# Attention and a mixture of experts on one core: feed-forward lagged by one group, routing moved into the first stage, row transfers alternated with quarter steps of the weight split

## The chip, the cores and the metric

The kernel runs on one core of one Trainium2 chip. The metric is the device time of one launch in microseconds, the median of several runs; lower is better.

## The reference

The input x has 4 batches of 1024 tokens with 128 features, in fp32. The output is x plus causal attention plus a feed-forward part, both taken from the normalised rows xn:

```
xn     = layernorm(x)
q, k   = xn @ w_q, xn @ w_k                       # 64 columns each
attn   = softmax(causal(q @ k.T / 8)) @ (xn @ w_v1 @ w_v2)
logits = xn @ w_router.T                          # 16 experts, the largest one is taken
s      = sigmoid(largest logit)
gate, up = split((s * xn) @ gate_up_proj[e])      # 128 -> 2 x 256
expert = (up * silu(gate)) @ down_proj[e]         # 256 -> 128
shared = (silu(xn @ w_gate.T) * (xn @ w_up.T)) @ w_down.T
out    = x + attn + shared + expert
```

## The kernel before

Tokens lie in 32 tiles of 128 rows; four tiles make a group (8 groups), two groups a batch. The products that need precision are done as three fp32r products of high and low parts, so `xt` (the transposed rows) is split into `xth` and `xtl`, and each expert's weights `we_raw` into `weh` (ACT) and `wel` (the low parts; experts 8 to 15 on POOL, 0 to 7 on DVE). Each engine has its own instruction stream, written by hand; semaphores join them.

**First stage** (`phase_a`, `step(b, more)` of each engine: batch 0 and 3 written out, 1 and 2 in a loop). For each group: `normalize` (DVE writes `xn`), `transpose_x` (TensorE), `keep_xt` (ACT copies and rounds), `xt_lo` (DVE), `project_x` (values and router logits, then q and k), `gate_up` in two halves and `down` (the shared feed-forward part), with `gate`, `hidden` and `add_shared` on ACT and DVE. The down product of a group follows its own gate and up within a step. `top_logit`, `score_tanh`, `to_score` and `choose` make the score and the one-hot choice; POOL raises the variance to the power -1/2 (`rsqrt`) and writes rows multiplied by their score (`scaled_rows`).

**Routing.** After the first stage DVE scans the one-hots (`sum_tiles`), TensorE counts (`rank`), DVE turns the counts into places (`place_experts`, `place_tokens`). POOL then sends the 32 row tiles to their slots in DRAM (`scratch`) by indirect transfers, at most four in flight (`FLY`), and after them computes its eight `wel`. SP loads rows back, two tiles (one pair) at a time, when all 32 have landed.

**Attention** (`phase_c`). For each batch and tile: scores into `big`, `row_max` (DVE), `exp` (ACT), `transposes` of the probabilities and `keep_pt`, `weigh` into `acc`. `first_half(b, first)` with `first` true also holds the routing steps. The q and k rows are reloaded per batch (`load_raw`) and split (`split_q_hi`, `split_q_lo`, `split_k`). Batches 0, 1 and half of 2 stand before the experts, the rest behind them (`phase_e`).

**Experts** (`phase_d`, 24 pairs of row tiles). TensorE in step p: gate and up of pair p, down of p-2, transpose of the hidden part of p-1, transpose of the rows of p+2. ACT and DVE split the rows (`rows_hi`, `rows_lo`), form `esg` (SiLU) and `eh` (the product) and copy; POOL scatters the results into `y_rows`. The first step needs all 16 `wel`, the down weights and the table of experts.

## Time and profile before

| what | us |
|---|---|
| median of 3 runs | 243.8 |
| lowest and highest | 241.42 and 246.7 |
| profiled execution, its own time | 243.56 |
| span of its instructions | 241.7 |
| TensorE busy | 212.3 (88%) |
| DVE busy | 154.2 (64%) |
| ACT busy | 122.3 (51%) |
| POOL busy | 118.1 (49%) |

The profile is of one execution. Its span runs from the first to the last instruction. The engines are PE (TensorE; PEld is its weight loads), DVE (VectorE), ACT (ScalarE), POOL (GpSimd) and SP (SyncE, whose queue starts transfers). Line numbers are those of the kernel. Matmuls overlap, so a busy share of 1 is not the peak.

### The profile page before, as it was taken

The numbers are of one execution on the slowest core, as the hardware profiler recorded it, in microseconds if no ns is written. First come the engines' busy times: TensorE is split into PE (matmuls) and PEld (weight loads), VectorE is DVE, ScalarE is ACT, GpSimd is POOL, SyncE is SP. The second block draws the span as 40 slices with busy tenths as digits, with TensorE's granted clock in tenths as the row PEclk, the third lists the DMA queues.
The fourth block names the chain that finished last, engine by engine and source line by source line (L and its number), as shares of the span: only waits on it lengthen the run. The fifth ranks groups of instructions, "written<-read, shape, count | busy, mean of one in ns | idle before, by whom it ended". The sixth has DMA issues, their size and how long they took to land.

```text
span 241.7 us, 4994 instructions
## 1 busy us (share of the span) xinstructions
PE 212.3 (88%) x1411; PEld 185.2 (77%) x1413; DVE 154.2 (64%) x373; ACT 122.3 (51%) x281; POOL 118.1 (49%) x134
## 2 busy tenths in 40 slices
PE   4598998989957599999993599999999999899993
PEld 4587896978835488988982388998998998798792
DVE  3948688786687855669669745885655656404511
ACT  2365576555851466675765034443433433555741
POOL 1706033060110577757799006676666666735910
PEclk9889999999998799999999599999999999999999
DMA  6999999960002511461361112233233221008931
GB/s 170 374 377 322 168 169 134 307 162 12 1 0 56 150 46 55 96 177 47 75 178 44 37 40 67 76 88 85 84 96 88 67 83 35 0 3 248 310 95 43
DMA packets 30003, 28.19 MB, mean 117 GB/s; under 512 B 2563, under 2 KB 27146, under 8 KB 29344
## 3 DMA queue, kind: packets, MB, share of 16 engines
q1 hardware_dynamic: 27456, 23.72, 39.6%
q0 software_dynamic: 2528, 4.22, 5.7%
q8 instruction: 11, 0.18, 0.3%
q14 instruction: 8, 0.07, 0.1%
HBM read 14.25 MB, written 10.46 MB: 102 GB/s over the span
## 4 chain that ended last, share of the span: by engine, by line
PE 74%; DVE 10%; issue 6%; DMA 3%; ACT 3%; POOL 2%; SPq 0%; DVEq 0%; POOLq 0%; ACTq 0%
PE acc L1116 13%; PE acc L1197 9%; PE big L977 7%; PE big L979 6%; PE mid L1100 6%; PE big L978 6%; PE acc L1024 5%; PE mid L1186 4%; PE big L1087 4%; PE big L1084 4%; DMA ws_raw<-w_small 3%; PE mid L1067 2%; DVE wel L720 2%; DVE xn L496 2%; PE mid L1002 2%
## 5 line engine op out<-in xcount | busy, mean ns | idle before, releaser
L436 POOL DMA_INDIRECT y_rows<-y,ids x47 | 46.2, 984 | 35.2 <-ACT y L945 17.6
L426 POOL DMA_INDIRECT scratch<-rows,slot x32 | 32.1, 1004 | 22.3 <-DVE slot L654 11.6
L1116 PE MATMUL acc<-vr_all,pt 128*128 128x128 f32 x288 | 40.2, 277 | 0.5 <-ACT pt L888 0.3
L677 DVE TENSOR_REDUCE negmax<-big 128x1 f32<-128x128 f32 (+7 forms) x32 | 23.9, 754 | 22.5 <-PE big L1087 22.4
L1116 PEld LDWEIGHTS acc<-vr_all,pt 128*128 128x128 f32 x288 | 36.6, 191 | 1.8 <-issue 1.3
L881 ACT ACTIVATE prob<-big,negmax 128x128 f32<-128x128 f32 (+7 forms) x32 | 23.8, 742 | 21.4 <-DVE negmax L677 21.3
L761 DVE COPY eht<-mid 128x512 f32<-128x512 f32 (+1 forms) x24 | 16.3, 680 | 26.0 <-PE mid L1186 25.9
L888 ACT COPY pt<-mid 128x512 f32<-128x512 f32 (+3 forms) x48 | 22.8, 476 | 14.1 <-PE mid L1100 13.5
L945 ACT COPY y<-acc 128x256 f32<-128x256 f32 (+1 forms) x24 | 8.8, 368 | 40.4 <-PE acc L1197 40.4
L400 POOL TENSOR_TENSOR rows<-xn,score 128x512 f32<-128x512 f32 (+1 forms) x8 | 8.5, 1068 | 40.0 <-DVE score L527 40.0
L1197 PEld LDWEIGHTS acc<-wed,eht 128*128 128x128 f32 x188 | 24.5, 191 | 3.9 <-issue 1.9
L1197 PE MATMUL acc<-wed,eht 128*128 x188 | 25.1, 276 | 1.2 <-DVE eht L761 1.2
L1100 PE MATMUL mid<-identf,prob 128*128 128x128 f32 x144 | 24.2, 280 | 0.9 <-ACT prob L881 0.9
L1084 PE MATMUL big<-k_hi,q_hl 128*128 128x512 f32 (+3 forms) x48 | 19.8, 412 | 4.5 <-ACT prob L881 4.2
L977 PE MATMUL big<-weh,xeh 128*128 x47 | 21.2, 450 | 0.7 <-issue 0.7
L1087 PE MATMUL big<-k_lo,q_hl 128*128 128x512 f32 (+3 forms) x48 | 19.6, 413 | 0.0
L979 PE MATMUL big<-weh,xel 128*128 x47 | 19.1, 406 | 0.0
L978 PE MATMUL big<-wel,xeh 128*128 x47 | 19.0, 404 | 0.0
L1100 PEld LDWEIGHTS mid<-identf,prob 128*128 128x128 f32 x144 | 17.6, 145 | 1.8 <-ACT prob L881 1.5
L766 DVE TENSOR_TENSOR eh<-esg,big 128x512 f32<-128x512 f32 (+1 forms) x24 | 16.0, 667 | 2.9 <-ACT esg L950 2.9
L1024 PEld LDWEIGHTS acc<-ws_raw,h 128*128 128x128 f32 x128 | 15.8, 200 | 2.3 <-issue 2.2
L1024 PE MATMUL acc<-ws_raw,h 128*128 128x128 f32 x128 | 16.7, 286 | 0.4
(122 smaller groups left out, 444.9 us busy)
## 6 DMA issues: line engine op xcount, KB each, us to landing
we_raw<-w_gate_up SPq DMA_DIRECT2D x4, 1024.0 KB, 12.4
scratch<-blank SPq DMA_DIRECT2D x1, 3096.0 KB, 29.3
xe<-scratch SPq DMA_DIRECT2D x24, 129.0 KB, 2.2
wed<-w_down SPq DMA_DIRECT2D x1, 2048.0 KB, 37.2
q_raw<-qk_all SPq DMA_DIRECT2D x8, 256.0 KB, 4.9
k_raw<-qk_all SPq DMA_DIRECT2D x8, 256.0 KB, 5.3
expert_out<-y_rows SPq DMA_DIRECT2D x8, 256.0 KB, 5.0
out<-res SPq DMA_DIRECT2D x8, 256.0 KB, 3.9
```

The costliest lines, as they stand in the source:

```text
L426: pool.indirect_dma_start(scratch, bass.IndirectOffsetOnAxis(ap=slot[:, t:t + 1], axis=0), rows[:, t, :], None).then_inc(row_sent[t % FLY] ...
L436: pool.indirect_dma_start(y_rows, bass.IndirectOffsetOnAxis(ap=ids[:, t:t + 1], axis=0), y[p % NY][:, t % 2, :], None, bounds_check=NT * P ...
L677: dve.tensor_reduce(negmax[:, i:i + 1], big[i % 2][:, 0:(i + 1) * P], AX.X, ALU.max, negate=True).then_inc(max_ready, 1)
L977: pe.matmul(dst, wh, mh, start=True, stop=False)
L978: pe.matmul(dst, wh, ml, start=False, stop=False)
L979: return pe.matmul(dst, wl, mh, start=False, stop=True)
L1024: last = pe.matmul(acc[u][:, cols], h[c][:, cols], ws_raw[:, DOWN0 + c * P:DOWN0 + (c + 1) * P], start=c == 0, stop=c == FC - 1)
L1084: pe.matmul(dst, q, k_hi[:, k0:k1], start=True, stop=False)
L1087: last = pe.matmul(dst, q, k_lo[:, k0:k1], start=False, stop=True)
L1100: last = pe.transpose(mid[n % 2][:, r * P:(r + 1) * P], prob[g * GT + r][:, kb * P:(kb + 1) * P], identf[:, :])
L1116: last = pe.matmul(acc[g][:, cols], pt[n % 2][:, cols], v, start=kb == 0 and r == 0, stop=True, skip_group_check=True)
L1197: last = pe.matmul(acc[q][:, v * P:(v + 1) * P], eht[q][:, v, c, :], flat(wed[:, bass.ds(e[v], 1), c * P:(c + 1) * P]), start=c == 0, stop ...
```

## The change

The feed-forward part of a group runs one group later: in step g TensorE projects group g, does the down product of g-2 and gate and up of g-1. `xth` and `xtl` get a third buffer. All loops of the first stage are written out. Normalised rows are written straight into `rows`, unscaled, with the score in an added column (a row has 130 numbers, 520 bytes, in place of 129), and POOL's `scaled_rows` is gone. The score is applied in the experts' stage: SiLU takes it as its scale, one tile at a time, and the product with `up` takes it as its scalar, one tile at a time; ACT copies the two scores of a pair into `slot_score` first. The count of tokens per expert, the scan (in halves) and `place_experts` move into the end of the first stage; `rank` adds the experts' starts and a large constant at the chosen expert by two further matmuls, so that `place_tokens` is one reduction and one small step. `name_experts` comes after the batch's last row maximum. The 12 extra transposes (`warm_up`) in the first attention half go. POOL alternates each row transfer with a quarter (128 columns) of a `wel`. `weh` is made three experts at a time from step 2 on.

The diff, cut to its core:

```
+            def weights_lo(e, part):
+                cols = slice(part * FE // 2, (part + 1) * FE // 2)
                 pool.wait_ge(weh_ready, e + 1)
-                pool.tensor_tensor(flat(wel[:, bass.ds(e, 1), :]), flat(we_raw[:, bass.ds(e, 1), :]),
-                                   flat(weh[:, bass.ds(e, 1), :]).bitcast(F32), ALU.subtract
-                                   ).then_inc(wel_ready, 1)
-
-            def step(b, more):
-                scaled_rows(b, 0)
-                if more:
-                    for u in range(2):
-                        rsqrt(b + 1, u)
-                scaled_rows(b, 1)
-
-            phase_a(pool, step)
-
+                last = pool.tensor_tensor(flat(wel[:, e:e + 1, cols]), flat(we_raw[:, e:e + 1, cols]),
+                                          flat(weh[:, e:e + 1, cols]).bitcast(F32), ALU.subtract)
+                if part == PARTS - 1:
+                    last.then_inc(wel_ready, 1)
+
+            for b in range(1, B):
+                for u in range(2):
+                    rsqrt(b, u)
...
+            pool.wait_ge(score_ready, NG)
             for t in range(NT):
                 if t >= FLY:
                     pool.wait_ge(row_sent[t % FLY], 16 * (t // FLY))
                 pool.indirect_dma_start(scratch, bass.IndirectOffsetOnAxis(ap=slot[:, t:t + 1], axis=0),
                                         rows[:, t, :], None).then_inc(row_sent[t % FLY], 16)
-
-            for e in range(ON_DVE, NE):
-                weights_lo(e)
+                weights_lo(ON_DVE + t // PARTS, t % PARTS)
...
+            dve.wait_ge(x_loaded[1], 16)
+            statistics(1, range(BT // 2))
+            xt_lo(1)
+            top_logit(0)
+            statistics(1, range(BT // 2, BT))
+            for part in (statistics_2, statistics_3, statistics_4, statistics_5):
+                part(1)
+            hidden(0, 0)
+            top_logit(1)
+            normalize(2)
+            to_score(0)
+            choose(0, 0)
+            xt_lo(2)
+            hidden(0, 1)
+            to_score(1)
+            choose(0, 1)
+            dve.wait_ge(x_loaded[2], 16)
+            statistics(2, range(BT // 2))
+
+            def step(g):
+                b, u = g // 2, g % 2
+                if g > 2:
+                    hidden(g - 2, 1)
+                top_logit(g)
+                if g + 1 < NG:
+                    normalize(g + 1)
+                if u == 0:
+                    choose(b - 1, 2)
+                    if b + 1 < B:
+                        statistics(b + 1, range(BT // 2, BT))
+                    add_shared(g - 2)
+                    if b + 1 < B:
+                        for part in (statistics_2, statistics_3, statistics_4, statistics_5):
+                            part(b + 1)
+                    to_score(g)
+                    choose(b - 1, 3)
+                    if g == NG - 2:
+                        split_k(0, 0)
+                    hidden(g - 1, 0)
+                    xt_lo(g + 1)
+                    if g == NG - 2:
+                        split_q_lo(0, 0)
+                elif g < NG - 1:
+                    choose(b, 0)
+                    add_shared(g - 2)
+                    to_score(g)
+                    hidden(g - 1, 0)
+                    choose(b, 1)
+                    xt_lo(g + 1)
+                    if b + 2 < B:
+                        dve.wait_ge(x_loaded[b + 2], 16)
+                        statistics(b + 2, range(BT // 2))
...
+                dve.tensor_reduce(rt_slots[:, :], mid[0][:, :].rearrange("p (e t) -> p t e", t=NT), AX.X,
+                                  ALU.max).then_inc(ranks_used, 1)
                 dve.wait_ge(ranks_used, 1)
-                dve.tensor_tensor(rt_slots[:, :, :], rt_slots[:, :, :], onehot[:, :, :], ALU.mult
-                                  ).then_inc(slots_step, 1)
-                dve.wait_ge(slots_step, 1)
-                dve.tensor_reduce(slot[:, :], rt_slots[:, :, :].rearrange("p e t -> p t e"), AX.X, ALU.max
-                                  ).then_inc(slots_ready, 1)
...
+            for g in range(2, NG):
+                step(g)
+            choose(B - 1, 0)
+            choose(B - 1, 1)
+            add_shared(NG - 3)
+            choose(B - 1, 2)
+            choose(B - 1, 3)
+            sum_tiles(0)
+            hidden(NG - 2, 0)
+            sum_tiles(1)
+            hidden(NG - 2, 1)
+            to_score(NG - 1)
+            hidden(NG - 1, 0)
+            place_experts()
+            hidden(NG - 1, 1)
+            add_shared(NG - 2)
...
                         row_max(b, i)
                         if i == 1:
+                            place_tokens()
                             split_k(0, 1)
                             split_q_lo(0, 1)
-                            add_shared(B - 1, 1)
-                            place_experts()
-                            place_tokens()
-                        if i == 3:
-                            name_experts()
+                        if i == 2:
+                            add_shared(NG - 1)
                 row_max(b, BT - 2)
                 row_max(b, BT - 1)
+                if first:
+                    name_experts()
...
-                    dve.tensor_tensor(eh[q][:, 0:n, :], esg[q][:, 0:n, :],
-                                      big[q][:, :].rearrange("p (v f) -> p v f", v=2)[:, 0:n, FE:2 * FE],
-                                      ALU.mult).then_inc(eh_ready, 1)
+                    for v in range(n):
+                        last = dve.scalar_tensor_tensor(out=eh[q][:, v, :], in0=esg[q][:, v, :],
+                                                        scalar=slot_score[:, m, v:v + 1],
+                                                        in1=big[q][:, v * GC + FE:(v + 1) * GC], op0=ALU.mult,
+                                                        op1=ALU.mult)
+                    last.then_inc(eh_ready, 1)
...
+                gate(g - 1, 0)
+                if g + 1 < NG:
+                    keep_xt(g + 1)
+                else:
+                    split_q_hi(0, 1)
+                gate(g - 1, 1)
...
+            load_table(ACT.Exp)
...
-                    act.activation(esg[q][:, 0:n, :], big[q][:, :].rearrange("p (v f) -> p v f", v=2)[:, 0:n, 0:FE],
-                                   ACT.Silu).then_inc(esg_ready, 1)
+                    act.wait_ge(scores_kept, p + 1)
+                    for v in range(n):
+                        last = act.activation(esg[q][:, v, :], big[q][:, v * GC:v * GC + FE], ACT.Silu,
+                                              scale=slot_score[:, m, v:v + 1])
+                    last.then_inc(esg_ready, 1)
                 if live(p + 2, loop):
-                    rows_hi(p + 2, q)
-
-            def rows_hi(p, q):
+                    rows_hi(p + 2, q, (m + 2) % NY)
+
+            def rows_hi(p, q, m):
                 act.wait_ge(xet_done, p + 1)
                 n = used(p)
                 act.copy(flat(xeh[q][:, 0:n, :]), mid[0][:, 0:n * P]).then_inc(xeh_ready, 1)
+                if not isinstance(p, int) or p >= 3:
+                    act.wait_ge(eh_ready, p - 2)
+                act.copy(slot_score[:, m, :], xe[q][:, :, SCORE]).then_inc(scores_kept, 1)
...
+            transpose_x(0)
+            transpose_x(1)
+            warm_up(6)
             pe.wait_ge(v12_kept, 1)
+            project_x(0)
+            gate_up(0, 0)
+            project_x(1)
+            transpose_x(2)
+            gate_up(0, 1)
+            for g in range(2, NG):
+                project_x(g)
+                down(g - 2)
+                gate_up(g - 1, 0)
+                if g + 1 < NG:
+                    transpose_x(g + 1)
+                gate_up(g - 1, 1)
+
+            def count():
+                pe.wait_ge(const_made, CONSTS)
+                pe.wait_ge(tiles_summed, 2)
+                pe.wait_ge(qk_kept[1], FIRST + B)
+                pe.matmul(mid[1][:, 0:NE], onesb[:, :], upto_tile[:, :, NT - 1], start=True, stop=True
+                          ).then_inc(counted, 1)
 
             def rank():
+                pe.wait_ge(starts_step, 4)
                 pe.wait_ge(vr_kept[1], FIRST + 2 * B)
                 pe.matmul(mid[0][:, :], before[:, :], flat(onehot[:, :, :]), start=True, stop=False)
+                pe.matmul(mid[0][:, :], onesb[:, :], flat(upto_tile[:, :, :]), start=False, stop=False)
+                pe.matmul(mid[0][:, :], chosen[:, :], flat(onehot[:, :, :]), start=False, stop=False)
+                pe.matmul(mid[0][:, :], per_row[:, :], spread(starts_b[:, :], NT), start=False, stop=True
                           ).then_inc(ranked, 1)
+
+            gate_up(NG - 1, 0)
+            count()
+            gate_up(NG - 1, 1)
+            down(NG - 2)
+            rank()
...
-                    if first and n == GT - 1:
-                        weigh(b, n)
-                        warm_up(12)
+                    if not (b == B - 2 and n == GT - 1):
                         transposes(b, n + 1)
-                    else:
-                        if not (b == B - 2 and n == GT - 1):
-                            transposes(b, n + 1)
-                        weigh(b, n)
+                    weigh(b, n)
```

`normalize` and `transpose_x` read and write `rows[:, g * GT + t, 0:P]` in place of `xn[u][:, t, :]`. The constants `PARTS = 4`, `XB = 3` and `CHOSEN = float(1 << 20)` are new; `weights_lo` of DVE is unchanged.

## Rows read from the trace of the kernel before

**Rows 1.** The page: TensorE's granted clock in 40 slices of 6.04 us.

```profile
PEclk9889999999998799999999599999999999999999
```

**Rows 2.** Windows: length, busy us (instructions) of PE, PEld, DVE, ACT, POOL, clock, DMA, GB/s.

```profile
24.00:39.00 15.00, 14.26 (x88) 11.89 (x87) 12.09 (x40) 9.45 (x21) 4.10 (x4) 1.00 1.29 160
...
69.00:82.00 13.00, 6.28 (x35) 4.96 (x36) 10.67 (x21) 4.57 (x11) 1.56 (x2) 0.85 0.36 84
126.00:140.00 14.00, 7.07 (x38) 5.61 (x37) 11.29 (x18) 4.67 (x10) 6.89 (x6) 0.76 0.16 38
...
150.00:160.00 10.00, 10.00 (x73) 9.20 (x72) 8.03 (x18) 4.45 (x12) 7.08 (x7) 1.00 0.28 80
```

**Rows 3.** Timeline of TensorE, first stage: start, length, operation, [idle before it and releaser].

```profile
25.07 0.90 PE L1002 MATMUL mid<-ws_raw,xt 128*128 128x144 f32 x6
...
38.50 0.33 PE L994 MATMUL acc<-identf,xn 128*128 128x128 f32 x1 [0.65 <-DVE xn L496]
...
40.07 0.90 PE L1002 MATMUL mid<-ws_raw,xt 128*128 128x144 f32 x6
...
47.15 0.90 PE L1002 MATMUL mid<-ws_raw,xt 128*128 128x144 f32 x6
...
48.90 1.95 PE L1024 MATMUL acc<-ws_raw,h 128*128 128x128 f32 x16
```

**Rows 4.** Timeline, start of the first stage: POOL's power step and the last transpose of group 2.

```profile
20.27 2.00 POOL L368 TENSOR_TENSOR ln<-ln,minus_half 128x4 f32<-128x4 f32 x2 [1.01 <-DVE ln L488]
...
23.51 0.33 PE L994 MATMUL acc<-identf,xn 128*128 128x128 f32 x1 [0.65 <-DVE xn L496]
```

**Rows 5.** Timeline around the routing.

```profile
68.90 0.30 PE L1084 MATMUL big<-k_hi,q_hl 128*128 128x128 f32 x1 [0.24 <-DVE h L509]
...
71.70 0.19 PE L1058 MATMUL mid<-upto_tile,onesb 128*128 128x16 bf16 x1 [2.31 <-DVE upto_tile L629]
...
76.53 0.17 DVE L637 TENSOR_SCALAR rt_small<-mid 128x16 f32<-128x16 f32 x1
...
78.83 1.01 DVE L654 TENSOR_REDUCE slot<-rt_slots 128x32 uint32<-128x512 f32 x1
...
80.14 1.20 POOL L426 DMA_INDIRECT scratch<-rows,slot  x1 [11.55 <-DVE slot L654]
...
81.15 0.47 PE L1084 MATMUL big<-k_hi,q_hl 128*128 128x512 f32 x1 [4.19 <-ACT prob L881]
```

**Rows 6.** POOL's row transfers: busy us, mean ns | idle before; and the last one.

```profile
L426 POOL DMA_INDIRECT scratch<-rows,slot x32 | 32.1, 1004 | 22.3 <-DVE slot L654 11.6 <-issue 8.8 <-DMA scratch<-rows,slot 1.9
...
122.05 0.96 POOL L426 DMA_INDIRECT scratch<-rows,slot  x1 [0.30 <-issue]
```

**Rows 7.** Timeline ahead of the experts, and DVE's low parts (ns min/median/max).

```profile
123.03 9.86 POOL L405 TENSOR_TENSOR wel<-we_raw,weh 128x512 fp32r<-128x512 f32 x8
...
126.91 15.00 SPq L320 DMA_DIRECT2D xe<-scratch  x5
...
L720 DVE TENSOR_TENSOR wel<-we_raw,weh x8: 677/682/5519, 109.3 to 134.6; 128x512 fp32r<-128x512 f32 x8
...
129.28 0.41 PE L1067 MATMUL mid<-identf,xe 128*128 128x128 f32 x2 [0.90 <-ACT pt L888]
...
136.60 0.79 PE L977 MATMUL big<-weh,xeh 128*128 x1 [0.22 <-issue]
```

**Rows 8.** Timeline of one expert step, then ACT's groups by shape between 140 and 205 us.

```profile
168.69 0.38 PE L1067 MATMUL mid<-identf,xe 128*128 128x128 f32 x2
...
170.18 0.42 DVE L775 TENSOR_TENSOR xel<-mid,xeh 128x256 fp32r<-128x256 f32 x1
...
171.62 0.38 PE L1067 MATMUL mid<-identf,xe 128*128 128x128 f32 x2
...
L950 ACT ACTIVATE esg<-big 128x512 f32<-128x512 f32 x23 | 13.9, 604 | 3.6 <-PE big L979 3.6
L958 ACT CAST xeh<-mid 128x256 fp32r<-128x256 f32 x22 | 8.3, 379 | 0.1
```

More of the change, by code:

```diff
@@ L50, in build @@
     NP = NS // 2
-    ROW = P + 1
+    ID, SCORE, ROW = P, P + 1, P + 2
     VR = P + NE
@@ L121, in build @@
         ids = sb("ids", [P, NS], U32)
-        blank = sb("blank", [P, ROW])
-        xe = [sb(f"xe{q}", [P, 2, ROW]) for q in range(2)]
+        slot_score = sb("slot_score", [P, NY, 2])
+        blank = nc.alloc_sbuf_tensor_at("blank", [P, ROW], F32, offset=top[0])
+        xe0 = sb("xe0", [P, 2, ROW])
+        (rt_slots, rt_small), rt_end = overlay(top[0], [("rt_slots", [P, NT], F32), ("rt_small", [P, 3, NE], F32)])
+        xe = [xe0, sb("xe1", [P, 2, ROW])]
+        assert rt_end <= top[0]
         q_raw = sb("q_raw", [P, S])
@@ L134, in build @@
         wsl = sb("wsl", [P, DOWN0 - QK0], F32R)
-        a, a_end = overlay(top[0], [(f"xn{u}", [P, GT, P], F32) for u in range(2)]
-                           + [(f"xth{u}", [P, GC], F32R) for u in range(2)]
-                           + [(f"xtl{u}", [P, GC], F32R) for u in range(2)]
+        a, a_end = overlay(top[0], [(f"xth{n}", [P, GC], F32R) for n in range(XB)]
+                           + [(f"xtl{n}", [P, GC], F32R) for n in range(XB)]
                            + [(f"sg{c}", [P, GC], F32) for c in range(FC)]
@@ L222, in repeat @@
             return ap[:, None, :].to_broadcast([ap.shape[0], n, ap.shape[1]])
-        def phase_a(eng, step):
-            step(0, True)
-            with eng.Fori(1, B - 1) as b:
-                step(b, True)
-            step(B - 1, False)
         def phase_c(first_half, second_half):
@@ L623, in split_k, with sum_tiles @@
                                   ).then_inc(k_lo_ready, 1)
-            phase_a(dve, step)
-            def sum_tiles():
+            def sum_tiles(part):
                 dve.wait_ge(onehot_ready, B)
-                dve.tensor_tensor_scan(flat(upto_tile[:, :, :]), flat(same_expert[:, :, :]), flat(onehot[:, :, :]),
+                e = slice(part * NE // 2, (part + 1) * NE // 2)
+                dve.tensor_tensor_scan(flat(upto_tile[:, e, :]), flat(same_expert[:, e, :]), flat(onehot[:, e, :]),
                                        0.0, ALU.mult, ALU.add).then_inc(tiles_summed, 1)
-            padded, ends, starts, rounded = (rt_small[:, n, :] for n in range(4))
+            padded, ends, rounded = (rt_small[:, n, :] for n in range(3))
             def place_experts():
-                dve.wait_ge(ranked, 1)
+                dve.wait_ge(counted, 1)
                 dve.tensor_scalar(rounded, mid[1][:, 0:NE], (P - 1) / 2, ROUND, ALU.add, ALU.add
@@ L756, in step @@
                 loop = r is not None
+                m = (r + 2) % NY if loop else p % NY
                 if live(p - 1, loop):
@@ L793, in _, with keep_xt @@
         def _(act):
-            def keep_xt(b, u):
+            def keep_xt(g):
+                b, u = g // 2, g % 2
                 act.wait_ge(xt_done[u], FIRST + b + 1)
-                if not (isinstance(b, int) and b == 0 and u == 0):
+                if g:
                     act.wait_ge(vr_done[1 - u], b + u)
@@ L870, in _ @@
             act.copy(ws_raw[:, V10:V10 + P], mid[1][:, 0:P]).then_inc(v12_kept, 1)
-            keep_xt(0, 0)
-            phase_a(act, step)
+            keep_xt(0)
+            keep_logits(0)
+            keep_xt(1)
+            keep_qk(0)
+            score_tanh(0)
+            keep_logits(1)
+            gate(0, 0)
+            keep_qk(1)
+            score_tanh(1)
+            keep_xt(2)
+            gate(0, 1)
+            for g in range(2, NG):
+                step(g)
+            for c in range(FC):
+                gate(NG - 1, c)
+            load_table(ACT.Exp)
             def exp(b, i):
@@ L938, in step @@
                 loop = r is not None
+                m = (r + 2) % NY if loop else p % NY
                 if live(p - 2, loop):
@@ L1027, in down @@
                 last.then_inc(ffn_done, 1)
-            def step(b, more):
-                project_x(b, 0)
-                if not (isinstance(b, int) and b == 0):
-                    down(b - 1, 1)
-                gate_up(b, 0, 0)
-                transpose_x(b, 1)
-                gate_up(b, 0, 1)
-                project_x(b, 1)
-                down(b, 0)
-                gate_up(b, 1, 0)
-                if more:
-                    transpose_x(b + 1, 0)
-                gate_up(b, 1, 1)
             pe.wait_ge(const_made, 2)
```

256 lines of the change are left out of this document (100 added, 156 removed).

## Prediction

> **What bounds the kernel now.** I read the slices of the page first, then a table of windows, then the timeline of each window in which TensorE is not full. The granted clock dips at the start and twice later [rows 1]: at 72 to 85 us and at 133 to 139 us. The windows say the same: in a normal stretch TensorE is busy 14.26 of 15 us (projections) or 10.00 of 10 (experts), but only 6.28 of 13 us between 69 and 82, and 7.07 of 14 between 126 and 140 [rows 2]. So the program is TensorE work with two holes: the routing hole and the hole ahead of the experts. Between and behind them TensorE sets the pace. The expert loop repeats every 2.93 us (168.69 to 171.62) with TensorE full [rows 8], so nothing there moves unless another engine grows past it. All sums below are against the profiled execution: span 241.7, its own time 243.56, so 1.9 lie around the span; the median of the three runs is 243.8, the same within 0.1%, and I keep 243.6.
>
> **First stage, order of the feed-forward.** A batch of two groups takes 15.00 us (25.07 to 40.07); the first of the next two takes 7.08 (40.07 to 47.15), so the other of a pair takes 7.9. The 0.9 between them is where TensorE waits on the normalised tile, 0.65 at 38.50, with a slow patch around it [rows 3]. The change normalises a full group earlier and takes POOL's row scaling away, so that wait goes. I put a steady group at 6.95, a little under the 7.08: DVE is busy 12.1 of 15 us [rows 2], and the squeezed stage asks some 87% of it (12.1 of 13.9), so I give no more. Six groups at 7.5 become six at 6.95: 3.4 saved. Against it stand two losses. At the start TensorE now transposes group 2 ahead of the second half of group 0's gate and up, and group 2's normalised rows need all of batch 1's statistics. Before, POOL's power step for them began at 20.27 and the fourth transpose ran at 23.51 [rows 4]; the new order lets that step begin near 18.4 and the transposes end near 21, but 4.5 us of matmuls that stood before them (half of gate and up of group 0, half of group 1, one down) now stand behind: 21 + 4.5 = 25.5 against 23.8, a loss of 1.7. Lagging a group also leaves more behind the last projection. A group's 7.08 is a projection of 1.75 (47.15 to 48.90), a down of about 1.8, some 0.6 of transposes and wait, and so 2.95 of gate and up [rows 3]. The last projection now starts after half a gate and up from 21, at 22.5 + 5 x 6.95 = 57.3; from there one projection, two downs and two gate and ups with two waits of 0.1 make 11.4, so everything but the last down is through at 68.7. Before, that point was 68.9 [rows 5]. So the reordering alone gives about 0.2 us, from +2 (a group at 7.3) to -1.5 (at 6.7).
>
> **Routing hole.** Before: TensorE starts attention scores at 68.90, waits 2.31 for the scan of one-hots, then waits 4.19 more until 81.15, because DVE places experts and tokens (76.53 to 79.84) ahead of the third row maximum; the first row transfer starts at 80.14 [rows 5]. After: count and scan lie beside gate and up. Placing the experts stands behind the hidden product of the last group, which itself waits for the down at 68.7, so it ends near 68.7 + 0.65 + 0.85 = 70.2 and TensorE waits about 1.5. Four wide matmuls for the ranks (0.9), then two scores, and DVE does two row maxima and the new token placement: one 1.01 reduction and one small step in place of two 0.69 steps and the reduction [rows 5]. Slots are ready near 74.0, the first row transfer starts at 74.3: 5.8 earlier. DVE then still has 1.6 of splits and the third maximum (0.5) before its exponential (0.7) releases the scores that came at 81.15: now near 77.0. The attention is thus 4.1 earlier. The 12 warm-up transposes that go stood inside an exponential's wait, so they are worth nothing; their cover gone, a clock dip could cost some 0.5.
>
> **Row transfers and POOL.** Before: 32 transfers start 42.0 us apart in total (80.14 to 122.05: 1.35 each, of which 1.00 is busy and 0.30 idle at issue), then eight subtractions back to back in 9.86, 1.23 each [rows 6, 7]. Now each transfer is followed by a quarter subtraction. A quarter of 1.23 is 0.31; I take 0.40 for a fixed part. What nothing here shows is whether the 0.30 of issue still stands open behind a subtraction or runs beneath it. The subtraction itself follows the last transfer with no gap (122.05 + 0.96 = 123.01, then 123.03) [rows 6, 7], so the 0.30 is work ahead of a transfer, not behind one, and the sequencer is free while a subtraction runs. I take it as hidden: 1.00 + 0.40 + 0.06 = 1.46 a pair. Ends: 1.35 (nothing but the present pitch) and 1.76 (all added). At 1.46 the last transfer starts at 74.3 + 31 x 1.46 = 119.6, ends 120.6, lands about 2.8 later (3.9 before, when the last q and k loads were in its way), and a 2.2 us load puts rows in place at 125.8. TensorE wants them at 129.28 - 4.1 = 125.2 [rows 7]. So 0.6 is lost, and every 0.1 on the pitch above that costs 3.1 us.
>
> [...]
>
> **Hole ahead of the experts.** Before, rows were there at 129.28, but DVE's first low part, started at 127.92, took 5.52 us (median 0.68): it stood until POOL's eight subtractions were over at 132.9, and the first expert matmul came at 136.60 [rows 7]. Spread out, a quarter can hold DVE at most 0.4. Then four low parts take 2.5 from 127.9, rows split and transpose again, and the matmuls start near 131.8 in old time: 4.8 gained. The clock stood at half (1.2 of 2.4 GHz) from 133 to 139 us [rows 1], behind TensorE's wait, so some 2.7 us of the first expert matmuls ran at half rate: 1.4 more. The Trainium skill's "SBUF - State Buffer" (section "SBUF: two separate sides") says that two-input DVE work and a POOL operation hold a shared port pair exclusively. By that rule a quarter also waits for DVE's two-input steps, some 20 in this stage; at half of 0.69 each that would be 7 us more on POOL and about as much on the result, which is inside the bounds below. The trace agrees on the exclusion (5.52), but transfers among such steps were stretched only to 1.5 at most.
>
> **Experts.** Added per step of two tiles: the activation is split in two (2 x 0.38 for 0.60), a small copy on ACT (0.2), the product in two (0.15 more on DVE). The split row is ready at 170.60 and wanted at 171.62 [rows 8], so some 1.0 of cover hides 0.3. If it did not hide, 23 x 0.3 = 7 us would show. I charge 0.5 for the tail and the 520-byte rows. No work leaves this stage.
>
> **Sum.** 243.6 - 4.1 - 4.8 - 1.4 + 0.6 + 0.5 = 234.4; with a little for DVE held by the quarters I say **235**.
>
> **Rivals.** (1) *POOL's transfers become the late one.* The 0.30 stays open, pitch 1.76: last start 74.3 + 54.6 = 128.9, rows in place at 135.1 after end, landing and load, first expert matmul near 137 with the clock down again: nothing gained, 243. For it: every transfer in the trace has the 0.30 before it. Against it: the clean step from transfer to subtraction. (2) *POOL's pitch slower still*: quarters held by DVE's two-input steps on top of the open 0.30. At 1.92 or more the rows come 5 us later than in (1) and the kernel is slower than before: 248.5. It decides from a pitch of 1.92. (3) *The first stage pays*: DVE at 87% gives groups of 6.7 and no start-up loss, 232, or of 7.3, 237.
>
> **How the numbers follow.** Forecast 0.60 (own range 231.5 to 239, from the first stage's ends and a pitch of 1.40 to 1.55); rival 1 0.28 (240 to 246); rival 2 0.07; better than the forecast's range 0.05, through rival 3. The range goes into rival 1 and leaves out its upper end and rival 2: 231 to 244.5. The three runs before span 2.2%, so about 2% is what can be told from no change. Faster by over 2% (under 238.9) takes nearly all of the forecast and the better case, 0.63; same 0.30; slower 0.07.
>
> **What would show it.** Right: first row transfer at 73 to 76 us; 32 transfers at a pitch of 1.40 to 1.55; DVE's low parts all under 1.2; first expert matmul at 127 to 129 with no long wait of TensorE before it; expert step still 2.93 to 2.98. Wrong: a pitch over 1.6 with TensorE waiting for the row load, which is rival 1; an expert step over 3.0; or last projection later than 59, which is the first stage losing what it should give. The prediction fails most easily on the pitch.

## Result and the profile after

The changed kernel takes 248.85 us (median of 10 runs, 246.89 to 250.12) beside 243.72 for the kernel before: ratio 1.0229, 95% interval 1.0184 to 1.0274. It is slower, where I had forecast 235 and a range up to 244.5. That it is slower is clear of the interval; that it is slower by over 2% is not.

The profiled execution spans 246.8 us, 5.1 more than before. The page gives the clock by slices of 6.17 us, where [rows 1] had one dip at the start and two later:

```profile
PEclk9797999999999797999997599999999999999998
```

There are five now: two in the first 25 us, at 80 to 86, at 93 to 99, and at 130 to 142. The windows answer to [rows 2]:

```profile
9.00:24.00 15.00, 11.29 (x52) 9.69 (x53) 9.41 (x32) 6.94 (x16) 5.12 (x16) 0.77 1.07 359
24.00:39.00 15.00, 14.90 (x95) 12.75 (x94) 12.02 (x44) 11.12 (x24) 2.02 (x2) 1.00 1.28 165
...
69.00:82.00 13.00, 8.84 (x62) 7.34 (x62) 8.53 (x18) 4.80 (x12) 4.94 (x7) 0.98 0.22 53
82.00:100.00 18.00, 16.00 (x106) 14.45 (x104) 11.86 (x21) 10.00 (x23) 16.05 (x21) 0.82 0.23 70
...
130.00:140.00 10.00, 1.70 (x6) 1.11 (x6) 3.60 (x10) 2.29 (x7) 4.00 (x5) 0.64 0.17 47
```

The routing hole shrank: TensorE is busy 8.84 of 13 us from 69 to 82, against 6.28. Steady groups became full too (14.90 of 15 against 14.26). But the hole ahead of the experts grew: 1.70 of 10 us. The timeline shows what fills it. POOL first; these rows answer to [rows 5 to 7]:

```profile
76.47 1.18 POOL L422 DMA_INDIRECT scratch<-rows,slot  x1 [30.68 <-DVE slot L652]
77.68 0.72 POOL L407 TENSOR_TENSOR wel<-we_raw,weh 128x128 fp32r<-128x128 f32 x1
78.56 0.98 POOL L422 DMA_INDIRECT scratch<-rows,slot  x1 [0.16 <-issue]
79.58 0.47 POOL L407 TENSOR_TENSOR wel<-we_raw,weh 128x128 fp32r<-128x128 f32 x1
80.21 0.98 POOL L422 DMA_INDIRECT scratch<-rows,slot  x1 [0.17 <-issue]
...
132.91 0.98 POOL L422 DMA_INDIRECT scratch<-rows,slot  x1 [0.16 <-issue]
...
135.40 12.78 SPq L320 DMA_DIRECT2D xe<-scratch  x6
137.71 0.66 PE L1115 MATMUL mid<-identf,xe 128*128 128x128 f32 x2 [7.81 <-issue]
...
140.27 0.79 PE L1005 MATMUL big<-weh,xeh 128*128 x1 [0.22 <-issue]
```

The first transfer starts 3.7 us earlier than before, the last one 10.9 later: the pitch is (132.91 - 76.47) / 31 = 1.82 us, in place of 1.35. The row load can start at 135.40 only, and TensorE's first transpose of rows had waited 7.81 us for it. The view calls that wait "issue" because it found no releaser for it; the load issued just ahead, at 135.40, names it (in the kernel before, one of them lands 2.2 us after its issue in the median, which gives 137.6). The first expert matmul is 3.67 us later than before (140.27 to 136.60), and that is most of the 5.1. The rest is in the experts' stage: from the first expert matmul to the last transposes of attention it was 100.04 us (136.60 to 236.64) and is 101.43 (140.27 to 241.70). What follows the last transposes is 5.1 in both.

### The profile page after: what moved, and what is told of

Read it like the earlier page. It is cut to its first block, busy times and chain, and to the rows that moved or that the text cites. A ratio compares the mean times of both kernels' runs of the same rounds, so it can differ in the third digit from the quotient of the medians.

```text
span 246.8 us, 4882 instructions
## 1 busy us (share of the span) xinstructions
PE 214.3 (87%) x1399; PEld 185.5 (75%) x1401; DVE 154.7 (63%) x396; ACT 130.7 (53%) x329; POOL 120.4 (49%) x154
## 4 chain that ended last, share of the span: by engine, by line
PE 73%; DVE 11%; issue 9%; ACT 4%; DMA 1%; POOL 1%; DVEq 0%; ACTq 0%
PE acc L1164 12%; PE acc L1238 9%; PE big L1005 7%; PE big L1007 6%; PE big L1006 6%; PE mid L1148 6%; PE acc L1062 6%; PE mid L1227 4%; PE big L1132 4%; PE big L1135 4%; PE mid L1115 2%; PE mid L1035 2%; PE acc L1026 1%; DVE stats L455 1%; DMA res<-x 1%
## 5 line engine op out<-in xcount | busy, mean ns | idle before, releaser
L422 POOL DMA_INDIRECT scratch<-rows,slot x32 | 33.9, 1061 | 35.8 <-DVE slot L652 30.7
L1164 PE MATMUL acc<-vr_all,pt 128*128 128x128 f32 x288 | 42.1, 286 | 0.2
L1164 PEld LDWEIGHTS acc<-vr_all,pt 128*128 128x128 f32 x288 | 38.5, 201 | 1.4 <-issue 1.1
L1148 PE MATMUL mid<-identf,prob 128*128 128x128 f32 x144 | 24.9, 283 | 3.3 <-ACT prob L906 2.7
L370 POOL TENSOR_TENSOR ln<-ln,minus_half 128x4 f32<-128x4 f32 x8 | 8.1, 1027 | 30.8 <-DVE ln L482 30.8
L781 DVE SCALAR_TENSOR_TENSOR eh<-esg,slot_score,big 128x256 f32<-128x256 f32 x47 | 20.5, 477 | 3.6 <-ACT esg L974 3.1
L974 ACT ACTIVATE esg<-big,slot_score 128x256 f32<-128x256 f32 x47 | 19.9, 477 | 3.0 <-PE big L1007 3.0
L1132 PE MATMUL big<-k_hi,q_hl 128*128 128x512 f32 (+3 forms) x48 | 19.3, 402 | 2.5 <-ACT prob L906 1.8
L1135 PE MATMUL big<-k_lo,q_hl 128*128 128x512 f32 (+3 forms) x48 | 19.0, 401 | 0.0
L407 POOL TENSOR_TENSOR wel<-we_raw,weh 128x128 fp32r<-128x128 f32 x32 | 17.9, 559 | 1.0
```

What stands on the lines that cost most here:

```text
L422: pool.indirect_dma_start(scratch, bass.IndirectOffsetOnAxis(ap=slot[:, t:t + 1], axis=0), rows[:, t, :], None).then_inc(row_sent[t % FLY] ...
L1132: pe.matmul(dst, q, k_hi[:, k0:k1], start=True, stop=False)
L1135: last = pe.matmul(dst, q, k_lo[:, k0:k1], start=False, stop=True)
L1148: last = pe.transpose(mid[n % 2][:, r * P:(r + 1) * P], prob[g * GT + r][:, kb * P:(kb + 1) * P], identf[:, :])
L1164: last = pe.matmul(acc[g][:, cols], pt[n % 2][:, cols], v, start=kb == 0 and r == 0, stop=True, skip_group_check=True)
```

## Experiments

All times are medians; ratios are to the kernel before on the same chip, which took 243.89 beside e1 to e4, 243.28 beside e5 to e8, 244.74 beside e9 and e10, and 244.20 beside e11. So across these groups the ratios are to be compared, not the times. The profile of e4 is of an execution of 249.24, beside its median of 246.82. "First rows" is TensorE's first transpose of the loaded rows; "stage" runs from the first expert matmul to the last transposes of attention, in the profiled execution; "pitch" is the mean distance between the starts of two row transfers.

| run | us | ratio (95%) | first and last transfer | first rows | first expert matmul | stage |
|---|---|---|---|---|---|---|
| before | 243.7 | | 80.14, 122.05 | 129.28 | 136.60 | 100.04 |
| after | 248.85 | 1.0229 (1.0184 to 1.0274) | 76.47, 132.91 | 137.71 | 140.27 | 101.43 |
| e1 | 241.64 | 0.9930 (0.9886 to 0.9974) | 77.67, 118.88 | 128.31 | 133.49 | 102.83 |
| e2 | 249.11 | 1.0224 (1.0136 to 1.0312) | 78.74, 134.52 | 139.25 | 141.80 | 100.88 |
| e3 | 242.68 | 0.9937 (0.9891 to 0.9984) | 78.84, 120.09 | 131.01 | 135.03 | 101.45 |
| e4 | 246.82 | 1.0108 (1.0013 to 1.0203) | 77.32, 130.39 | 136.37 | 139.07 | 101.46 |
| e5 | 243.05 | 0.9972 (0.9928 to 1.0016) | 77.45, 119.14 | 126.57 | 133.86 | 102.82 |
| e6 | 240.10 | 0.9863 (0.9794 to 0.9932) | 75.29, 117.00 | 124.42 | 131.68 | 101.28 |
| e7 | 239.13 | 0.9810 (0.9738 to 0.9883) | 76.91, 118.48 | 129.40 | 133.53 | 99.76 |
| e8 | 243.37 | 1.0003 (0.9958 to 1.0048) | 83.83, 125.55 | 132.98 | 136.85 | 99.91 |
| e9 | 236.39 | 0.9673 (0.9626 to 0.9720) | 74.77, 116.18 | 124.20 | 128.16 | 101.30 |
| e10 | 239.20 | 0.9785 (0.9729 to 0.9842) | 76.66, 118.69 | 127.38 | 131.25 | 100.63 |
| e11 | 246.87 | 1.0138 (1.0079 to 1.0196) | 75.54, 130.93 | 135.81 | 138.35 | 101.24 |

**e1: POOL's old order.** In the changed kernel the 32 transfers go first and the eight whole low parts behind them.

```
                                         rows[:, t, :], None).then_inc(row_sent[t % FLY], 16)
-                weights_lo(ON_DVE + t // PARTS, t % PARTS)
+            for e in range(ON_DVE, NE):
+                weights_lo(e, PARTS - 1)          # with cols = slice(0, 2 * FE)
```

> The changed kernel with POOL's order of before: 32 row transfers first, then eight whole low parts. Theory A (the time was lost on the row path: the alternation set the pitch to 1.82 us and the rows came last): the pitch returns to 1.30 to 1.37, the last transfer starts at 117 to 119 us instead of 132.9, the first expert matmul at 132 to 135 instead of 140.3, and the time is 240 to 243.5 against 248.85. Theory B (the stages written out and the experts' stage with scores cost the time, the row path is only near): the first expert matmul moves by less than 3 us and the time stays over 246.

Measured: pitch 1.33, time 241.64. One edit takes 7.2 us off, and the kernel is 0.7% below the one before, less than the 2% that I called tellable. Theory A holds. The low parts of POOL and DVE now meet, as in [rows 7]; the timeline of e1, DVE:

```profile
128.01 4.11 DVE L735 TENSOR_TENSOR wel<-we_raw,weh 128x512 fp32r<-128x512 f32 x4
```

Four of them take 4.11 us; alone they take 2.49 (e9, below).

**e2: the alternation alone, in the kernel before.**

```
-            for e in range(ON_DVE, NE):
-                weights_lo(e)
+                weights_lo(ON_DVE + t // PARTS, t % PARTS)   # behind each of the 32 transfers, a quarter each
```

> The kernel before with one part of the change alone: each transfer followed by a quarter of a low part. Theory A: pitch 1.75 to 1.85 instead of 1.35, last transfer near 136 instead of 122.05, first expert matmul at 142 to 146 instead of 136.6, time 249 to 253 against 243.7. Theory B: the attention has slack for it and the time stays within 243 to 246.

Measured: pitch 1.80, 249.11, the first expert matmul at 141.80, a little earlier than expected. The alternation alone costs as much as the whole change, and TensorE waits for the rows in the same way; the timeline of e2, PE:

```profile
139.25 0.66 PE L1067 MATMUL mid<-identf,xe 128*128 128x128 f32 x2 [11.04 <-issue]
```

So it is both enough and, by e1, needed for the loss. The wider row is no part of it: a transfer takes 0.958 in the median in e1, with 520 bytes and no pieces between, and 0.983 in e2, with 516 bytes and pieces between.

**e3: POOL's low parts ahead of the transfers**, where POOL waited 30.7 us for the slots; the quarters behind the transfers go, and before the wait for `slots_ready` stands

```
+            for e in range(ON_DVE, NE):
+                weights_lo(e, PARTS - 1)          # with cols = slice(0, 2 * FE)
```

> The changed kernel with POOL's eight whole low parts ahead of the transfers, in the time in which POOL waits for the slots (46 to 76 us). Theory A: pitch near 1.35, last transfer at 118 to 121, TensorE's long wait for the rows goes, first expert matmul at 130 to 133, time 238 to 242. Rival C (POOL and DVE exclude each other in the first stage as they did ahead of the experts): DVE is held there by up to 8 x 1.25 = 10 us, the first transfer starts 3 us or more later than 76.5, and the time is 242 to 246.

Measured: pitch 1.33, the wait for rows gone, 242.68, which lies in C's range and just outside A's; the first expert matmul, at 135.03, is later than A's. The first transfer comes 2.4 later than in the changed kernel. Part of that is spread: in the five kernels with the same code up to this point (after, e1, e4, e5, e7) it comes at 76.47 to 77.67, so the early low parts cost 1.2 to 2.4, less than C's 3. Both effects are there. Windows from 54 to 69 us show TensorE at 12.91 busy of 15, where the changed kernel has 14.03, while POOL works 5.18 (e3's windows; columns as in [rows 2]):

```profile
54.00:69.00 15.00, 12.91 (x76) 10.33 (x74) 12.27 (x25) 9.11 (x20) 5.18 (x4) 1.00 0.00 0
```

**e4: halves behind the first 16 transfers, nothing behind the last 16.**

```
-                weights_lo(ON_DVE + t // PARTS, t % PARTS)
+                if t < PARTS * (NE - ON_DVE):
+                    weights_lo(ON_DVE + t // PARTS, t % PARTS)   # cols = slice(part * FE, (part + 1) * FE)
-PARTS = 4
+PARTS = 2
```

> The changed kernel with halves (256 columns) behind the first 16 transfers and nothing behind the last 16, so 16 fixed parts of a subtraction and 16 issue gaps fewer. If a quarter costs mainly its fixed part and the gap, the last transfer starts 3 us or more earlier (130 or before) and the time is 244.5 to 247.5. If it costs by its columns alone, the last transfer stays within 1 us of 132.9 and the time at 248 to 249.

Measured: 246.82, in the first expectation's range; the last transfer at 130.39, just short of its "130 or before". From the first transfer to the last it is 53.07 us, against 56.44 in the changed kernel, so the same columns in half as many pieces save 3.4 us there; the pieces themselves cost. The 2.0 us in the time are less sure, since the intervals of the two ratios overlap (1.0013 to 1.0203, 1.0184 to 1.0274). POOL's low parts in the changed kernel:

```profile
L407 POOL TENSOR_TENSOR wel<-we_raw,weh x32: 460/468/1195, 77.7 to 133.9; 128x128 fp32r<-128x128 f32 x32
```
In this run (e4):

```profile
L407 POOL TENSOR_TENSOR wel<-we_raw,weh 128x256 fp32r<-128x256 f32 x16 | 12.8, 797 | 0.5
```
And in e1:

```profile
L407 POOL TENSOR_TENSOR wel<-we_raw,weh 128x512 fp32r<-128x512 f32 x8 | 9.9, 1279 | 0.0
```

The first row is from the view of one line, the others from the groups by form. The first row gives ns min/median/max, the others busy us and mean ns. The median quarter is 0.468 and the mean whole 1.279, which puts the fixed part at (4 x 0.468 - 1.279) / 3 = 0.20, an estimate. It leaves 0.27 for 128 columns, and so 0.74 for a half; the median half took 0.742, the mean of 0.797 holds a few longer ones.

**e5: e1 with the 12 extra transposes back** in the first attention half.

```
+                    if first and n == GT - 1:
+                        weigh(b, n)
+                        warm_up(12)
+                        transposes(b, n + 1)
```

> The changed kernel with POOL's order of before (as in the run with whole low parts behind all transfers, 241.64) and with the 12 extra transposes put back into the first attention half. If the clock drop behind the seventh exponential was the price of taking them out, the window 82 to 100 us returns to a clock of 0.95 or more with no second drop, TensorE takes the first rows 1 to 1.5 us earlier than 128.3, and the time is 240 to 241. If DVE and ACT set the pace there, nothing moves beyond 0.5 us.

Measured: 243.05, outside the 240 to 241 that I expected, and not different from e1 or from before. The mechanism is as expected: the window 82 to 100 has clock 1.00 (0.91 in e1), and first rows come 1.7 us earlier, of which 0.2 was there before this window. But it is given back at once, because DVE reaches its low parts earlier, while POOL is still at its own; the timeline of e5, DVE:

```profile
126.28 6.07 DVE L735 TENSOR_TENSOR wel<-we_raw,weh 128x512 fp32r<-128x512 f32 x4
```

Four low parts take 6.07 in place of 4.11. The first of them takes 4.26 and ends at 130.5, right behind POOL's last one (120.11 + 9.88 = 129.99). The gain in clock was real and worth nothing while POOL's end stood behind it.

**e6: e5 with 14 extra transposes** while TensorE waits for the rows of group 2.

```
             project_x(1)
+            for _ in range(14):
+                pe.transpose(big[1][:, 0:P], identf[:, :], identf[:, :])
             transpose_x(2)
```

> As the run before with, in addition, 14 extra transposes into an unused accumulator while TensorE waits for the normalised rows of group 2. If that wait costs the clock, the window 9 to 24 us stays above 0.9 and the first row transfer starts 0.5 to 1.5 us earlier, time 239 to 240.5. If the extra transposes only delay the next real ones, 0 to 0.5 slower than the run before.

Measured: 240.10, ratio 0.9863. Transfers start 2.2 us earlier, more than expected, and all that follows moves with them. The window 9 to 24 has clock 0.89, no higher than in e5 (0.93), and below the 0.9 that I had asked for. That mean hides the cause, because in e6 a dip lies at its start (0.72 from 9 to 15, where e5 has 1.00). Behind the wait for the rows of group 2, windows of 20 to 26 us show e5 and then e6:

```profile
20.00:26.00 6.00, 5.25 (x20) 4.42 (x21) 3.31 (x13) 2.23 (x5) 1.21 (x2) 0.72 1.14 304
20.00:26.00 6.00, 5.78 (x36) 4.79 (x37) 4.51 (x19) 4.00 (x9) 0.58 (x1) 1.00 1.14 313
```

The dip behind the wait is gone. From the transposes of group 2 to the next down it is 5.8 us in e5 (20.75 to 26.53) and 4.2 in e6 (20.12 to 24.30), so 1.6 of the 2.2 come from the clock; 0.6 lay ahead of the wait. The kernels with the changed first stage and without the 14 transposes have clocks of 0.77 to 0.93 in the window 9 to 24, those with them 0.89 to 1.00.

**e7: e1 without the scores in the experts' stage.**

```
-                    for v in range(n):
-                        last = act.activation(esg[q][:, v, :], big[q][:, v * GC:v * GC + FE], ACT.Silu,
-                                              scale=slot_score[:, m, v:v + 1])
+                    act.activation(esg[q][:, 0:n, :], ..., ACT.Silu).then_inc(esg_ready, 1)
```

and the same for the product; the copy of the scores and the waits for it go.

> As the run with whole low parts behind all transfers (241.64), but the experts' stage leaves out the scores: one SiLU and one product for both tiles, no copy of scores, no waits for them. It leaves part of the computation out (the expert's output is of unscaled rows), so only its time is of use. If the score steps lengthen the experts' stage, the stretch from the first expert matmul to the last transposes of the attention goes back from 102.8 to 100 to 100.9 us and the time falls to 239 to 240.5. If the 1 us of slack hides them, as I predicted, both stay within 0.5 us.

Measured: 239.13, and the stage falls from 102.83 to 99.76. The four kernels without score steps have stages of 99.76 to 100.88 (before, e2, e7, e8), the nine with them 100.63 to 102.83; the means are 100.15 and 101.60. So the score steps cost some 1.4 us, an estimate, since the stages differ by 1.1 and 2.2 within the two sets; and 3.1 between e7 and e1. TensorE is hardly ever seen waiting for DVE or ACT there. Some 1.8 of the 3.1 can be seen. The expert matmuls stand 0.43 apart, at half clock, until 137.9 in e1 and until 136.6 in e7, which is worth some 0.7. And TensorE waits 2.0 in e1 from 133.4 to 197, and 0.9 in e7; the difference stands about these two places (the timeline of e1, PE):

```profile
151.75 0.44 PE L1117 MATMUL mid<-identf,xe 128*128 128x128 f32 x2 [0.60 <-DMA xe<-scratch]
165.12 0.49 PE L1007 MATMUL big<-weh,xeh 128*128 x1 [0.58 <-issue]
```

e5 has two such waits as well (0.52 and 0.60), and they are most of why these two kernels have 102.8: from the start of its stage TensorE waits 1.9 in e5 and 0.8 in e6, which is 1.1 of the 1.5 between them. Why the load of a pair of rows was late there is not shown.

**e8: seven of POOL's low parts ahead of the transfers, in the kernel before.**

```
+            for e in range(ON_DVE, NE - 1):
+                weights_lo(e)
             pool.wait_ge(slots_ready, 1)
...
-            for e in range(ON_DVE, NE):
-                weights_lo(e)
+            weights_lo(NE - 1)
```

> The kernel before with seven of POOL's eight low parts ahead of the row transfers (the time in which it waits for the slots), nothing else. DVE's first low part ahead of the experts then no longer stands until POOL is through: its maximum falls from 5.5 to under 1.5 us and the first expert matmul comes at 132 to 134 instead of 136.6. Time 239.5 to 241.5 against 243.9, as good as the changed kernel with POOL's old order. If POOL and DVE exclude each other in the routing as well, slots come 2 us later or more and the gain is under 1.5.

Measured: 243.37, no difference. The stall ahead of the experts is gone (DVE's longest low part is 0.683), and it came back in the routing: slots 3.7 us later. Of these, 1.1 were there before POOL's first low part (the hidden product that starts at 67.95 in the kernel before starts at 69.04), and some 0.8 came in the last one-hots and the scan. The other 1.9 are two DVE steps. These two steps, with both inputs in SBUF, took 0.69 each in the kernel before at this place, and here (the timeline of e8, DVE, and POOL's row beside them) 1.65:

```profile
76.11 1.65 DVE L623 TENSOR_TENSOR k_lo<-k_raw,k_hi 128x512 fp32r<-128x512 f32 x1
77.78 1.65 DVE L613 SCALAR_TENSOR_TENSOR q_hl<-q_raw,q_hl 64x512 fp32r<-64x512 f32 x1
69.65 10.92 POOL L405 TENSOR_TENSOR wel<-we_raw,weh 128x512 fp32r<-128x512 f32 x7
```

**e9 and e10: e6 with four, or all eight, low parts ahead.**

```
+            for e in range(ON_DVE, ON_DVE + 4):       # + 8 in e10
+                weights_lo(e, PARTS - 1)
             pool.wait_ge(slots_ready, 1)
...
-            for e in range(ON_DVE, NE):
+            for e in range(ON_DVE + 4, NE):           # none in e10
```

> The fastest kernel so far (whole low parts behind the transfers, both sets of extra transposes, 240.1) with four of POOL's eight low parts ahead of the transfers and four behind. POOL then ends near 123, before DVE's four low parts start near 124. If the exclusion of DVE and POOL is what holds the first expert matmul at 131.7, it comes at 128 to 129.5 and the time is 236.5 to 238.5. If the four early ones cost DVE as much in the first stage, the first transfer starts 2 us or more later than 75.3 and the time stays at 239 to 241.

> The same with all eight ahead of the transfers. The last four then fall at 50 to 60 us, among DVE's steps for the last groups. If contention grows with the number of early low parts, the first transfer starts 1 us or more later than with four, and the time is 238.5 to 240.5; if it costs nothing there, it equals the run with four.

Measured: 236.39 and 239.20. With four, POOL's second set ends at 122.2, before DVE begins, and DVE is not held. The timeline of e9, POOL:

```profile
117.17 4.99 POOL L407 TENSOR_TENSOR wel<-we_raw,weh 128x512 fp32r<-128x512 f32 x4
```
And DVE:

```profile
123.91 2.49 DVE L738 TENSOR_TENSOR wel<-we_raw,weh 128x512 fp32r<-128x512 f32 x4
```

With eight, the last four fall at 54 to 64 us, among DVE's steps for the last groups, and the first transfer comes 1.9 us later. e9 is the fastest version, 3.3% below the kernel before by its ratio, where the changed one is 2.3% above. It keeps the changed kernel's order of the first stage and of the routing.

**e11: the changed kernel with both sets of extra transposes**, quarters left in.

```
+            warm_up and the 14 transposes of e5 and e6
                 weights_lo(ON_DVE + t // PARTS, t % PARTS)   # unchanged
```

> The changed kernel as it is, quarters behind every transfer, with both sets of extra transposes. They gave 1.5 to 3 us with POOL's old order. If the row path ends the stretch ahead of the experts, only the earlier start of the transfers counts: pitch still 1.80 to 1.85, first expert matmul earlier by as much as the first transfer (0 to 1.5 us), TensorE's wait for the rows 8 us or more, time 246.5 to 249. If the attention ended it, the time falls by 3 us or more, below 246.

Measured: 246.87, pitch 1.79, and TensorE waits 7.90 for the rows, the last two just under what I expected. With the earlier start of the transfers (0.9) and the slightly smaller pitch the first expert matmul gains 1.9, more than the 0 to 1.5 of the expectation. On POOL's old order the same transposes took the ratio from 0.9930 (e1) to 0.9863 (e6); here they take it from 1.0229 to 1.0138. So with the quarters in place they bring a little, and leave the kernel slower than before. The row path stays the late one while the quarters are in it.

## Why the prediction was wrong, point by point

**The step that failed** is the pitch of the alternation in "Row transfers and POOL". I wrote "1.00 + 0.40 + 0.06 = 1.46 a pair"; it was 1.82, over the 1.76 that I had called "all added". By terms: the quarter took 0.56 in the mean (0.468 in the median) where I had 0.40; the 0.30 of issue ahead of a transfer was neither hidden nor whole but 0.17, plus 0.03 ahead of the quarter; the transfer itself 1.06 in the mean, not 1.00. An undisturbed pair is 0.98 + 0.03 + 0.47 + 0.17 = 1.65, as from 78.56 to 80.21 in the rows above. The other 0.17 is stretch: 17 of the 64 transfers and quarters took longer than the rest, 5.4 us in all. Each of the 17 overlaps one of the 19 DVE steps with two inputs in SBUF that fall in this stretch, and each of the 19 overlaps one of the 17. That is exclusion, by all that the rows show; in the kernel before the transfers alone already had 1.5 us of such stretch. The longest quarter, 1.20, stands beside such a step (the timeline of the changed kernel, DVE and POOL):

```profile
89.40 0.93 DVE L656 TENSOR_TENSOR rt_over<-slot_first,rt_small 1x768 f32<-1x768 f32 x1
89.45 1.20 POOL L407 TENSOR_TENSOR wel<-we_raw,weh 128x128 fp32r<-128x128 f32 x1
```

31 x (1.82 - 1.46) = 11.2 us, and I had said that every 0.1 costs 3.1. What I made of it is also a lesson: rival 1 was right in its mechanism, the row load as the late one, and the sum turned on a gap that no row of before showed behind a subtraction. The 0.60 I gave to its being hidden came from one row about the other side of a transfer.

**The sum, with the measured terms.** The first expert matmul was forecast at 136.6 - 4.1 - 4.8 + 0.6 = 128.3 and came at 140.27, 12.0 later: 11.2 from the pitch, 2.2 from the later first transfer, less 1.4 because the rows followed the start of the last transfer by 4.8 where I had 6.2. The clock term of 1.4 was not gained either, since the clock was at 0.51 from 140 to 143, under the first expert matmuls as before. With 0.9 more in the experts' stage this makes 234.4 + 12.0 + 1.4 + 0.9 = 248.7, and the profiled execution took 248.62. Two slips of mine change nothing: 119.6 + 1.0 + 2.8 + 2.2 is 125.6, not 125.8, and six groups at 0.55 save 3.3, not 3.4.

**The size of the quarter, and what I dismissed.** My 0.40 was too low; the median is 0.468, an undisturbed quarter. I had also written down 7 us more from exclusion on POOL and dismissed it, since transfers had been stretched little; the trace shows 0.17 a pair, 5.3 us. The rule of the Trainium skill's "SBUF — State Buffer" (section "SBUF: two separate sides"), that DVE work with two SBUF inputs and a POOL operation hold a shared port pair exclusively, had pointed that way.

**The bounds.** The upper end took each term at its undisturbed size and added no exclusion; rival 2, which did, got 0.07 and "248.5 from a pitch of 1.92". The time came out at 248.85 with a pitch of 1.82, because the transfers also began 2.2 us later than I had reckoned (76.47, not 74.3) and the stage behind grew. That it matches rival 2's 248.5 is chance, for rival 2's condition was not met.

**First stage.** Steady groups came out better than the 7.5 of before, and short of my 6.95: TensorE's projections of groups 2 and 7 start at 23.60 and 59.17, which is 7.1 a group, and in two of the five it waits for a hidden product (0.51 and 0.57). The last projection was forecast at 57.3, and 59.17 is past the 59 that I had named as a sign of being wrong. The start was worse too. I took the transposes of group 2 to end near 21, and they did, but the clock was at half (1.2 of 2.4 GHz) just behind TensorE's wait for the normalised rows:

```profile
20.19 1.15 PE L1026 MATMUL acc<-identf,rows 128*128 128x128 f32 x4 [2.45 <-DVE rows L489]
20.99 0.77 PE L1005 MATMUL big<-xth,wsh 128*128 128x512 f32 x1
21.57 0.63 PE L1006 MATMUL big<-xtl,wsh 128*128 128x512 f32 x1
```

Matmuls stand 0.43 apart in place of 0.23. The down before the ranks began at 69.67, and I had it end at 68.7; it ended at 71.6, 2.9 late. 1.1 of that came by the first of these projections (22.5 forecast), 0.8 in the five groups, and 1.0 behind the last projection. 73.43 is where the rank matmuls start, with a wait of 1.81 (1.5 forecast).

**Routing hole.** Right in kind: waits of 1.81 and 1.79 in place of 2.31 and 4.19. The scores that came at 81.15 came at 79.53, 1.6 earlier, not 4.1; 2.2 of the missing 2.5 is the lateness with which the slots came (first transfer at 76.47, not 74.3).

**Warm-up transposes.** I had "worth nothing", with 0.5 at risk. Without them TensorE waits 2.00 for an exponential and the clock drops behind it; e5 puts it at 1.5 us of the attention. That was a cover I named and priced too low.

**DVE's low parts.** Right: 0.95 at most in place of 5.52. In e8, e9 and e10, where POOL's low parts are not beside DVE's, that hole is gone too (at most 0.734), so their meeting was its cause; e8 and e10 show where else it can be paid.

**Experts.** Charged 0.5, measured 1.4 in the profile and up to 3.1 in e7 against e1. The step "some 1.0 of cover hides 0.3" failed in part. The terms were larger than I had them; the groups by form of the changed kernel from 140 to 205 us give (busy us, mean ns):

```profile
L974 ACT ACTIVATE esg<-big,slot_score 128x256 f32<-128x256 f32 x42 | 17.7, 477 | 3.0 <-PE big L1007 3.0
L781 DVE SCALAR_TENSOR_TENSOR eh<-esg,slot_score,big 128x256 f32<-128x256 f32 x42 | 18.3, 477 | 3.6 <-ACT esg L974 3.1
```

The activation is 2 x 0.48, not 2 x 0.38, and the product 2 x 0.48 for 0.68, which adds 0.28, not 0.15. Over 16 steps an expert step took 3.04 (151.85 to 200.47 between transposes of rows) against 2.99 before (150.89 to 198.68): most of the cover held.

**In e9 the places are near the forecast**: first expert matmul at 128.16 (128.3 by my sum), time 236.39 against the forecast 235. It got there by four low parts ahead of the transfers and by the extra transposes, not by the alternation.

## What to carry to other kernels

Before work is put between the links of a serial chain, multiply what it adds by the number of links, with the fixed part of each piece (0.20 us here) and the gap behind it (0.17, in place of 0.30 without a piece), and put the sum against the slack of what waits for the last link. Here the pieces added 14.5 us to the transfers. The slack was 2.4 us at most, an estimate: in the changed kernel TensorE's first rows follow the last transfer by 4.80, which in the kernel before would have been 126.85, against 129.28. (As the kernel before ran, its load started at 126.91 and took 2.2, which left next to nothing.) An idle engine's time ahead of the chain is free of that, but only as far as no other engine's steps are held by it: four low parts there cost nothing that shows (e9), eight cost 1.9 us (e10). A gain that a trace shows (e5) can be absorbed at once by the next wait; find the next wait before taking the gain as small. A clock averaged over a window can hide a dip that is gone (e6), so look at the stretch behind the wait.

## What the runs showed of the hardware

A small subtraction between two indirect transfers shortens the gap ahead of the next transfer from 0.30 us to 0.17 and is not hidden in it (e2: pitch 1.80 in place of 1.35). POOL's subtraction of 128 columns costs 0.47, of 256 columns 0.74, of 512 columns 1.28 (changed kernel, e4, e1). A DVE step with two SBUF inputs that met POOL's back-to-back subtractions waited to the end of POOL's last one in the kernel before (5.52), in e5 (4.26) and in e1 (2.31); in e8, among seven that also stood back to back (10.92 us for the seven), such steps went from 0.69 to 1.65 only, and POOL's own went up to 2.17. Why they were let in there is not shown. Extra transposes in TensorE's waits of 2 us kept its granted clock at 1.00 in the stretch behind them (e5, 82 to 100 us; e6, 20 to 26 us), where it was 0.91 and 0.72 without them.
